# Kept products in the spectral stage, a separate last chunk, skip products made ahead, and one sample's slices a step later

**Trace summary.** How to read it: one execution, slowest core, us unless ns; L and a number is a source line. 1 busy time by engine, 2 the same in 40 slices (tenths; PEclk the granted TensorE clock), 3 DMA queues, 4 the chain that set the end, 5 groups by cost and what they waited for, 6 DMA issues and landing times.

```text
span 884.5 us, 19981 instructions
## 1 busy us (share of the span) xinstructions
PE 774.6 (88%) x7794; PEld 535.7 (61%) x7794; DVE 549.7 (62%) x1752; ACT 390.4 (44%) x586; POOL 428.7 (48%) x422
## 2 busy tenths in 40 slices
PE   0788999999998966667699999999999999999995
PEld 0577778887885845556355555655556565565552
DVE  5997898888502322222137777767777676777666
ACT  0454555545620100000026556565655655665664
POOL 0786778777810000000015556555655655655765
PEclk9977999989956988888699999999999999999999
DMA  9798998989799999999695587686776777675542
GB/s 347 274 326 295 315 296 281 297 291 312 251 323 418 378 417 420 408 416 406 222 262 176 195 293 233 225 286 214 261 252 227 239 265 244 230 267 198 202 168 119
DMA packets 126735, 248.76 MB, mean 281 GB/s; under 512 B 8370, under 2 KB 83762, under 8 KB 114610
## 3 DMA queue, kind: packets, MB, share of 16 engines
q1 hardware_dynamic: 122946, 242.48, 77.5%
q10 hardware_dynamic: 3696, 5.01, 1.6%
HBM read 176.03 MB, written 71.43 MB: 280 GB/s over the span
## 4 chain that ended last, share of the span: by engine, by line
PE 25%; POOL 25%; issue 17%; DVE 15%; DMA 15%; ACT 2%; SPq 0%; ACTq 0%; POOLq 0%; DVEq 0%
POOL arena L554 14%; DMA arena<-in_w_spec 11%; POOL l_r L546 10%; DVE ln_st L1133 6%; DVE gn_st L1086 6%; PE ps L619 5%; PE ps L603 4%; PE ps L699 3%; PE ps L585 3%; PE ps L796 2%; PE ps L805 1%; DMA arena<-in_x 1%; PE ps L667 1%; PE ps L831 1%; PE ps L854 1%
## 5 line engine op out<-in xcount | busy, mean ns | idle before, releaser
L546 POOL TENSOR_TENSOR l_r<-l_w,minus_half 128x8 f32<-128x8 f32 x64 | 105.4, 1647 | 373.8 <-DVE l_w L1125 373.8
L554 POOL TENSOR_TENSOR arena<-arena 128x1024 f32<-128x1024 f32 x63 | 149.5, 2373 | 3.2 <-ACT arena L1030 3.1
L1008 ACT ACTIVATE arena<-ps,gn_cur 128x1024 f32<-128x1024 f32 x64 | 71.3, 1115 | 145.6 <-PE ps L805 145.6
L1238 DVE TENSOR_TENSOR arena<-ps,arena 128x1024 f32<-128x1024 f32 x64 | 78.4, 1225 | 90.0 <-PE ps L854 89.7
L796 PE MATMUL ps<-arena,skip_s 128*128 128x512 f32 x256 | 121.2, 596 | 5.0 <-issue 3.8
L1133 DVE BATCH_NORM_STATS2 ln_st<-ps 128x6 f32<-128x128 f32 x512 | 108.0, 282 | 26.1 <-PE ps L585 26.1
L699 PE MATMUL ps<-arena,extra 128*16 128x128 f32 x2048 | 83.0, 322 | 39.4 <-DMA arena<-in_w_spec 36.0
L1253 DVE BATCH_NORM_STATS2 l_st<-ps 128x6 f32<-128x128 f32 x512 | 107.1, 283 | 0.0
L913 ACT ACTIVATE extra<-ps 128x512 f32<-128x512 f32 x128 | 76.3, 596 | 69.5 <-DVE ln_st L1133 68.8
L699 PEld LDWEIGHTS ps<-arena,extra 128*16 128x16 f32 x2048 | 69.2, 114 | 53.2 <-DMA arena<-in_w_spec 38.9
L585 PE MATMUL ps<-c_ident,arena 128*128 128x128 f32 x512 | 79.6, 306 | 22.4 <-POOL arena L493 22.0
(11 more groups left out here) (80 smaller groups left out, 1089.2 us busy)
## 6 DMA issues: line engine op xcount, KB each, us to landing
arena<-in_x SPq DMA_DIRECT2D x63, 1024.0 KB, 6.2
arena<-in_w_spec SPq DMA_DIRECT2D x11, 4224.0 KB
out_dram<-arena SPq DMA_DIRECT2D x63, 512.0 KB, 3.4
arena<-spec_x SPq DMA_DIRECT2D x32, 512.0 KB, 7.1
spec_x<-arena SPq DMA_DIRECT2D x126, 128.0 KB, 3.4
spec_x<-arena SPq DMA_DIRECT2D x62, 256.0 KB, 2.7
arena<-in_w_spec SPq DMA_DIRECT2D x15, 1024.0 KB, 22.0
arena<-spec_x SPq DMA_DIRECT2D x8, 1024.0 KB
```

Of the source, the lines that this page charges most:

```text
L546: nc.gpsimd.tensor_tensor(l2_r[i % 2][:, :], l2_w[i % 2][:, 3, :], minus_half[:, :], ALU.pow)\
L554: nc.gpsimd.tensor_tensor(ob[i % 2], r2[i % 2], xb[:, k * STEP:(k + 1) * STEP], ALU.add)\
L1238: nc.vector.tensor_tensor(rr[i % 2], banks(6 if last and n < B * STEPS - 1 else 2, 2), g[i % 4], ALU.add).then_inc(s_r, 1)
```

**Old kernel.**

| what | value |
|---|---|
| time, median of 3 | 884.68 us (884.14 to 885.09) |
| the profiled execution's own time | 886.34 us, span 884.5 us |
| busy: TensorE matmul, weight load | 774.6 us (88%), 535.7 us (61%) |
| busy: VectorE, ScalarE, GpSimd | 549.7 us (62%), 390.4 us (44%), 428.7 us (48%) |
| DMA | 248.76 MB, mean 281 GB/s |
| mean granted TensorE clock | 0.923 of full speed |

**Computes.**

```python
y = _ln_ch(x, ln1_g, ln1_b)                  # layer norm over 128 channels
xf = _sht(y)                                 # rfft over longitude, Legendre over latitude
yf = einsum('bihw,oihw->bohw', xf[:, :, :32, :32], w)   # complex weights, 32 x 32 modes
y = _isht(pad(yf))                           # inverse Legendre, then irfft
y = y + _conv1x1(x, skip_w, skip_b)          # skip product
y = _gelu(y)
z = _ln_ch(y, ln2_g, ln2_b)
z = _conv1x1(_gelu(_conv1x1(z, fc1_w, fc1_b)), fc2_w, fc2_b)
return _gelu(y + z)
```

**Patch.**

- Products of chunks 8 to 14 are copied to `kept`, a tile over the spectra that are used up by then. In the second stage only the rows of sample 0 (2 of 16) of chunks 8 to 15 are stored; `kept_rows` and the last chunk's `chunk_rows` are stored later on SyncE's queue, and sample 1's products are loaded after them.
- The last chunk of sample 0 no longer belongs to the common round trip: chunks 0 to 14 are parked and turned without waiting for it, and its own 8 partitions of `z_t` are filled by ScalarE's store to `scratch[1]` and `last_chunk_rows`.
- The last weights come in pieces of 8, 12, 8 and 5 terms; the first quarter of chunk 3's weights is issued earlier.
- For sample 0, step 1's skip products are made in banks 6 and 7 ahead of step 0's inverse DFT; slices of sample 1 are made in steps 2 to 5 instead of 1 to 4. The warming matmuls are 1, 2 and 1 calls instead of 5 and 5.

The diff, without the declarations of the semaphores:

```diff
 RUN = WEIGHTS * 4 // 8
+KEPT = CHUNKS // 2 - 1
 QUARTERS = ((0, 9), (9, 17), (17, 25), (25, 33))
 PIECES = ((0, 8), (8, 16), (16, 24), (24, TERMS))
+LAST_PIECES = ((0, 8), (8, 20), (20, 28), (28, TERMS))
 EARLY = {(0, 1): ((0, 0),), (0, 3): ((0, 1),), (0, 5): ((0, 2),), (0, 7): ((0, 3),),
...
         extra = sb("extra", 2 * COMP * C // 2 + CHUNKS * TERMS)
-        x_spec = sb("x_spec", CHUNKS * 2 * B * TERMS).ap()\
-            .rearrange("p (j r s t) -> p j r s t", j=CHUNKS, r=2, s=B)
+        spectra = sb("x_spec", CHUNKS * 2 * B * TERMS)
+        x_spec = spectra.ap().rearrange("p (j r s t) -> p j r s t", j=CHUNKS, r=2, s=B)
+        kept = spectra[:, 0:KEPT * 9 * C].rearrange("p (j k) -> p j k", j=KEPT)
...
         s_wp = [sem(f"s_wp{k}") for k in range(4)]
         s_ya = sem("s_ya")
...
         s_zx = [sem(f"s_zx{k}") for k in range(TURNS)]
         s_y = sem("s_y")
...
+        def last_chunk_rows(k0, k1):
...
+            per = LAT // 2 // TURNS
+            return (z_t[CHUNKS - 1:128:CHUNKS, per * k0 * C:per * k1 * C].rearrange("p (n o) -> p n o", o=C),
+                    scratch[1].rearrange("(n a j o) -> a n j o", a=8, j=CHUNKS, o=C)
+                    [:, per * k0:per * k1, CHUNKS - 1, :])
...
+        def product_tile(j):
...
+            return kept[:, j - CHUNKS // 2, :] if CHUNKS // 2 <= j < CHUNKS - 1 else ys[j % 2]
...
             t0, t1 = QUARTERS[q]
-            return spec_y[:, j, t0:t1, :].rearrange("p t o -> p (t o)"), ys[j % 2][32 * q:32 * q + 16, 0:(t1 - t0) * C]
+            return spec_y[:, j, t0:t1, :].rearrange("p t o -> p (t o)"), product_tile(j)[32 * q:32 * q + 16, 0:(t1 - t0) * C]
...
+        def first_rows(j, q):
...
+            t0, t1 = QUARTERS[q]
+            return (spec_y[0:2 * B:B, j, t0:t1, :].rearrange("p t o -> p (t o)"),
+                    product_tile(j)[32 * q:32 * q + 16:B, 0:(t1 - t0) * C])
...
+        def kept_rows(q):
...
+            t0, t1 = QUARTERS[q]
+            return (spec_y[:, CHUNKS // 2:CHUNKS - 1, t0:t1, :].rearrange("p j t o -> p j (t o)"),
+                    kept[32 * q:32 * q + 16, :, 0:(t1 - t0) * C])
...
             park_waves(PAIRS, 0, 2, (0,))
+            sp.wait_ge(s_leg, 2 * B - 3)
+            load_piece(3, 3, 0)
             for e in range(2):
...
             sp.wait_ge(s_leg, 2 * B - 2)
-            load_weights(3, 3)
+            for k in range(1, 4):
+                load_piece(3, 3, k)
             for k in range(4):
...
             sp.dma_start(inv_p, inv_legendre).then_inc(s_ip, 16)
-            for k, (t0, t1) in enumerate(PIECES):
+            for k, (t0, t1) in enumerate(LAST_PIECES):
                 sp.dma_start(wt[SLOTS - 1][:, t0:t1, :, :], w_spec[CHUNKS - 1, :, t0:t1, :, :],
...
                     store_step(b, i)
+                    if b == i == 0:
+                        park_slice(1, SLICES - 1, 1)
                     if i % 2 and x_next:
...
                 park_slice(0, i, 0)
-            for e in range(2):
-                sp.wait_ge(s_yo[e], 64 * (CHUNKS // 2 - e))
-            for r in range(2):
-                dst, src = product_rows(0, r, CHUNKS - SLOTS, CHUNKS - 1)
-                sp.dma_start(dst, src).then_inc(s_yt1, 16)
             sp.wait_ge(s_ya, CHUNKS)
...
             for q in (2, 3):
+                dst, src = first_rows(CHUNKS - 1, q)
+                sp.dma_start(dst, src).then_inc(s_yk[2], 16)
+            park_chunks(CHUNKS - SLOTS, CHUNKS - 1, s_zd3, 1, s_zo)
+            sp.wait_ge(s_zo, 32 * SLICES)
+            turn_spectrum(0, 0)
+            load_pixels(0, 1)
+            turn_spectrum(1, 0)
+            sp.wait_ge(s_yt0, 32)
+            sp.wait_ge(s_yt2, 32)
+            sp.wait_ge(s_yt1, 32)
+            for q in range(4):
+                dst, src = kept_rows(q)
+                sp.dma_start(dst, src).then_inc(s_rest, 16)
+            sp.wait_ge(s_yt, 32)
+            for q in range(4):
                 dst, src = chunk_rows(CHUNKS - 1, q)
-                sp.dma_start(dst, src).then_inc(s_yo[1], 16)
-            park_chunks(CHUNKS - SLOTS, CHUNKS - 1, s_zd3, 1, s_zo3)
-            sp.wait_ge(s_yo[1], 64 * CHUNKS // 2)
-            dst, src = product_rows(0, 0, CHUNKS - 1, CHUNKS)
-            sp.dma_start(dst, src).then_inc(s_yt, 16)
-            load_pixels(0, 1)
-            park_chunks(CHUNKS - 1, CHUNKS, s_zd, SLICES, s_zo)
-            sp.wait_ge(s_zo3, 32)
-            sp.wait_ge(s_zo, 32 * SLICES)
-            for k in range(TURNS):
-                turn_spectrum(k, 0)
-                if k == 0:
-                    load_products(1)
+                sp.dma_start(dst, src).then_inc(s_rest, 16)
+            sp.wait_ge(s_zo3, 16)
+            sp.wait_ge(s_zx[1], 16)
+            dst, src = last_chunk_rows(1, 2)
+            sp.dma_start(dst, src).then_inc(s_zn[1], 16)
+            turn_spectrum(2, 0)
+            sp.wait_ge(s_rest, 128)
+            load_products(1)
             load_pixels(0, 2)
+            turn_spectrum(3, 0)
             load_pixels(0, 3)
-            for i in range(SLICES):
+            sp.wait_ge(s_zx[2], 16)
+            sp.wait_ge(s_zx[3], 16)
+            dst, src = last_chunk_rows(2, 4)
+            sp.dma_start(dst, src).then_inc(s_zn[2], 16)
+            for k in range(3):
+                sp.wait_ge(s_zn[k], 16)
+            for i in range(SLICES - 1):
                 park_slice(1, i, 1)
...
                 for blk in range((TERMS + 3) // 4):
-                    if last and blk in (0, 2, 4, 6):
-                        pe.wait_ge(s_wp[blk // 2], 16)
+                    for k, (t0, _) in enumerate(LAST_PIECES):
+                        if last and 4 * blk == t0:
+                            pe.wait_ge(s_wp[k], 16)
                     for r in range(2):
...
                     pe.wait_ge(s_zd, SLICES * b + i)
+                    if b == 1 and i == 0:
+                        pe.wait_ge(s_g1, 2)
                 if i == 0 and not first:
...
                     pe.wait_ge(s_sks, b + 1)
+                at = 6 if first and i == 1 else 0
                 if first and i == 0:
                     pe.wait_ge(s_zd, 2)
-                else:
+                elif first and i == 2:
+                    pe.wait_ge(s_g1, 1)
+                elif not (first and i == 1):
                     pe.wait_ge(s_g1, b * STEPS + i)
                 lats = xb[:, i * STEP:(i + 1) * STEP].rearrange("p (k e l) -> p e k l", e=2, l=LON)
-                for e in range(2):
-                    nc.tensor.matmul(banks(e, 1), skip_s[:, :], lats[:, e, :, :], start=True, stop=False)
+                if not (first and i == 1):
+                    for e in range(2):
+                        nc.tensor.matmul(banks(e, 1), skip_s[:, :], lats[:, e, :, :], start=True, stop=False)
                 if first and i == 0:
-                    stay_warm(2, 5)
+                    lats = xb[:, STEP:2 * STEP].rearrange("p (k e l) -> p e k l", e=2, l=LON)
+                    pe.wait_ge(s_zd3, 1)
+                    for e in range(2):
+                        nc.tensor.matmul(banks(6 + e, 1), skip_s[:, :], lats[:, e, :, :], start=True, stop=False)
+                    stay_warm(2, 1)
                 if i % 2 == 0:
                     pe.wait_ge(s_zx[i // 2], 16 * b + 16)
+                    if first:
+                        pe.wait_ge(s_zn[min(i // 2, 2)], 16)
                 for k in range(TILES // 2):
...
                         rows = slice(COMP * e, COMP * e + COMP)
-                        ins = nc.tensor.matmul(banks(e, 1)[:, k * LON:(k + 1) * LON],
+                        ins = nc.tensor.matmul(banks(at + e, 1)[:, k * LON:(k + 1) * LON],
                                                z_t[rows, n * 128:(n + 1) * 128], c_idft[rows, :],
...
                         project(n - 3, i - 3, last)
-                    if not last and first <= i < SLICES + first:
-                        inverse_slice(b + 1, i - first, False)
+                    if not last and 2 * first <= i < SLICES + 2 * first:
+                        inverse_slice(b + 1, i - 2 * first, False)
                     if not (first and i < 2):
...
             product(CHUNKS - 1, 1, SLOTS - 1, CHUNKS // SLOTS, False, MODES)
+            stay_warm(2, 1)
             pe.wait_ge(s_zd, SLICES - 1)
...
             inverse_chunks(CHUNKS - SLOTS, CHUNKS - 1, 6).then_inc(s_il3, 1)
-            stay_warm(2, 5)
+            stay_warm(2, 2)
             pe.wait_ge(s_ya, CHUNKS)
...
                 act.wait_ge(s_mix, j + 1)
-                if j > 1:
+                if 1 < j < CHUNKS // 2:
                     act.wait_ge(s_yo[e], 64 * (j // 2))
-                nc.scalar.activation(ys[e][:, 0:4 * C], banks(3 * e, 1), ACT.Copy).then_inc(s_ya, 1)
+                elif j == CHUNKS - 1:
+                    act.wait_ge(s_yo[e], 64 * (CHUNKS // 4))
+                elif j > 1:
+                    act.wait_ge(s_cx, j + 2)
```

(49 more changed lines are left out.)

**Predicted.** It took transfers at 420 GB/s to bound the product stage, then a string of short steps, and TensorE the steady state. 4.0 + 0.8 + 6.3 + 3.1 - 2.5 = 11.7 us off 884.7 gave 873.0 us, range 868.5 to 878.5.

**Outcome.** Run time went up by 1.1%.

The changed kernel took 894.11 us (median of 4 runs, 893.09 to 895.2) against 884.69 for the kernel before: a ratio of 1.0107 with a 95% interval of 1.009 to 1.0125, slower by about 9.4 us where 873.0 was forecast. The profiled execution took 894.44 us, with a span of 892.6.

A forecast was written before the change was run, and what follows sets the result against it.

The forecast's parts named there:

- 2.2 MB of rest rows, 5.3 us at 420 GB/s; I take back 2.5 us: Rest rows stored ahead of sample 1's products and around the small transfers: 5.3 us of transfer, 2.5 us subtracted from the gains.
- The prediction's own way to a slower kernel: Rest stores and extra round trips queue behind turns and pixels, TensorE stands still in steps 0 to 2: 887 us, chance 0.03.
- The terms for the gains: Product stage, last piece, last chunk's trip and step 1's sum: 4.0, 0.8, 6.3 and 3.1 us, 14.2 us of gains.
- Fewer bytes in the product stage, 4.0 us: Storing 2 instead of 16 rows for chunks 8 to 14 takes out 1.66 MB: 4.0 us at 420 GB/s.
- The shorter last piece and the end of the stage, 0.8 us: Last weight piece has 5 terms instead of 9; some 0.8 of the 1.89 us of product after it go.
- The last chunk's separate trip, 20.3 us down to 14.0: From last product to first sum, the last chunk goes alone with small transfers: 14.0 us instead of 20.3, 6.3 less.
- Step 1's skip products ahead, 3.1 us: Step 1's sum no longer waits for step 0's gelu and its own skip products: 3.1 us gained.
- The steady state keeps what the entry gives: Behind the entry, the steady state is TensorE's with the same work, so what the entry gains stays.

The follow-up runs named there:

- the four variants: Changed kernel with rest stores read from partitions 8 apart (884.43 us), without them (879.46), all rows stored in the product stage (881.33), rest stores after the small load (902.14).

**Why the prediction was wrong.**

The prediction was 873.0 us (868.5 to 878.5); the kernel took 894.1. Main cause: the deferred stores, which move all 16 rows of chunks 8 to 15 (`kept_rows` and the last chunk's `chunk_rows`, 2.16 MB) out of 16 adjacent partitions at a time, go at 103 to 117 GB/s. Two things wait for them: the load of 32 KB that brings the last chunk into the turned spectrum, without which the first sum cannot begin, and the products of sample 1. In the changed kernel it is the first that costs the time: TensorE stood idle for 19.94 us ahead of the first sum and did not wait for sample 1's products later. With the stores issued only after that load had landed the second cost as much: TensorE waited 19.00 us for sample 1's products, and the kernel took 902.1 us. With these stores left out and all else of the change in place the kernel took 879.5 us instead of 894.1; with them read from partitions 8 apart, with the same bytes, packets, destinations and order, it took 884.4.

- **The step that failed: "2.2 MB of rest rows, 5.3 us at 420 GB/s; I take back 2.5 us".** The rate of the product stage, of loads into 128 partitions, was given to stores out of 16. Issued later, with almost nothing beside them, they took 21.1 us. In the changed kernel the load of 32 KB beside them, on the other queue, took 17.4 us; without them 2.4. The term of 2.5 us should have been about 15: the ratio to the kernel before is 1.0107 with the stores and 0.9932 without, 15.5 of 884.7 us. The prediction's own way to a slower kernel had TensorE standing still in the first steps, as it did, but with the rest stores queueing behind turned loads and pixels; that the stores themselves would be slow and hold up a small load was not in it. Its 887 us and its chance of 0.03 for slower were far too low.
- **The gains were too high as well.** The terms for the gains came to 14.2 us. Without the deferred stores, so with nothing to take back, the kernel gained 6.0 (0.9932 of 884.7). Of the 21.1 us by which the forecast missed, some 13 are the stores and some 8 are these gains, in the four steps that follow.
- **Fewer bytes in the product stage, 4.0 us: right in kind, too large.** Storing all rows there again lengthened the wait on the weights from 98.2 to 101.4 us, so 3.1, and the stretch from the third product to the last from 130.6 to 133.1, so 2.5. Before the change the product stage ran at 420 GB/s with these very stores in it: between loads that write all partitions they cost no more than their bytes. That is why the profile before gave no warning.
- **The shorter last piece and the end of the stage, 0.8 us: about right.** With the new pieces and all rows in the stage it lasted 133.1 us against 133.7 before. From the end of the product of chunk 14 to that of chunk 15 it was 10.3 us before (415.60 to 425.92), 7.9 in the changed kernel's trace (411.08 to 418.97), but 9.6 to 10.0 in the four variants that share this part, so the 7.9 is not credited to the piece. The start of the wait on the weights, 2.8 us earlier after the change, lies between 303.99 and 309.02 in two of these variants, so it is not credited to the earlier piece of chunk 3's weights either.
- **The last chunk's separate trip, 20.3 us down to 14.0: missed even without the deferred stores.** There it was 18.8 us (422.92 to 441.68), a gain of 1.5 instead of 6.3. Its 128 KB store was put at 2 us and took 6.4, beside 1 MB of pixels and two turned loads of 512 KB issued within 1 us of it. Before the change the last chunk was parked in two stores of 64 KB, the later in 1.64 us, when the pixels issued at 434.10 had landed (5.6 us) and no turned load was issued yet. That the neighbours make the difference is likely; no run tested it.
- **Step 1's skip products ahead, 3.1 us: about 1.** From the first sum to step 3 it was 13.7 us before and 11.7 with all rows stored early, and one slice of 0.9 us of these 2.0 is only moved behind that point. These first sums also ran at the lower clock (the window, busy us of PE, PEld, DVE, ACT and POOL, then the granted clock, the DMA engines' busy share and GB/s; first the kernel with all rows early, then the kernel before):

```profile
441.60:445.40 3.80, 3.80 (x33) 3.58 (x34) 0.00 (x0) 1.11 (x1) 0.00 (x0) 0.50 0.82 221
440.00:446.00 6.00, 5.67 (x14) 2.21 (x12) 0.00 (x0) 0.00 (x0) 0.00 (x0) 1.00 0.46 133
```

  In the first, 32 matmuls took 3.79 us at a granted clock of 0.50 (1.2 GHz), after TensorE had stood idle from 437.6 on; before, two groups of 16 took 1.16 us each, with a clock of 1.00 (2.4 GHz) from 440 to 446 and TensorE kept busy until shortly before. That is 1.5 us of the missing 2.
- **The steady state keeps what the entry gives: held.** In the tail (end of the last product to step 3) the changed kernel loses 13.9 us against before, the last product ended 6.9 us earlier, and one slice of 0.9 us is still to do: 7.9, and the spans differ by 8.1. The same sum gives the spans of the four variants to within 1.0 us.

**What to carry to other kernels.**

Before deferring a transfer, ask what it will run beside: rows read from 16 adjacent partitions cost 2.5 to 3.7 us among weight loads into 128 partitions and over 15 us where they stood between the stages. Price a transfer by the partitions that it touches and not by the rate of the stage that it leaves; a busy share near 1 at a quarter of the usual GB/s is the sign. And a small load on another queue is not out of the way of such stores: what the next step waits for must be in before they start, and they must be done before their own reader comes.

**What the runs showed of the hardware.**

- Stores of packets of about 4 KB from 16 adjacent partitions: 103 to 117 GB/s at a busy share of 0.95 to 1.00; from 16 partitions 8 apart: 213 GB/s at 0.98. The port map of the Trainium skill, SBUF — State Buffer, section "Door 1: The DMA port swizzle", puts these on 4 and 8 ports.
- A queue of its own did not protect a small transfer. Of the 32 KB load on ScalarE's queue no packet was served before 449 us, though it was issued at 437.6. The view of transfers from 443 to 449 us lists SyncE's queue (q1: packets, MB, share of the 16 engines) alone, and so does that from 437.6 to 443; ScalarE's queue (q10) has its packets from 449 to 455:

```profile
q1 hardware_dynamic: 203, 0.72, 98.2%
```

```profile
q10 hardware_dynamic: 72, 0.03, 1.9%
```

- The issues stall too: the last four deferred stores, of 64 and 72 KB, took 9.61 us to issue on SyncE's queue, where two of 64 KB took 1.37 in the kernel before. Whether the queue was full or the engines too far behind, the runs do not tell.

```profile
426.85 1.37 SPq L458 DMA_DIRECT2D spec_y<-extra  x2
```
